# First layer of a four-layer graph network: sums carried across tiles inside the message stage, rows scattered during the node stage

## The edit

The carry across tiles is done in the message stage on the transposed sums: each tile's 96 x 125 sums get the last column of the tile before, where the target goes on. The table `agg1` is filled by scatters straight from `U`, issued by GpSimd in the node stage; loads of `agg1` blocks wait for as many groups as they need (`need_groups`, computed in the first stage from the sorted targets). GpSimd's two normalisation passes of the node stage become six VectorE passes and two ScalarE passes of one 96-wide row group each. `x2` is written over `x1`. In layer 2 the `dst` rows are gathered straight into `U`, one gather per tile as before, by an unrolled loop.

```diff
-    x2 = internal("x2_table", N)
+    x2 = x1[0:N, :]
...
# first stage, VectorE, after its pipeline (head_f, begun and two small transposes feed plook)
+                    v.wait_ge(s_need, 1)
+                    me.done(v.tensor_scalar(need_groups[:, :], plook[0:1, 0, 0:NB], 1.0, None, ALU.max))
...
# layer 1 message stage, ScalarE
+                            ready(act, s_m, o)
+                            free(act, s_msg, o, R)
+                            for u in range(GT):
+                                last = act.activation(C[o.slot][:, u, :], X[o.slot][:, u, :], ACT.Relu, bias=shift[o.pair()][:, u:u + 1], scale=norm[o.pair()].rstd[:, u:u + 1])
+                            last.then_inc(s_c, 1)
...
-                            act.activation(ST[o.pair()][:, :], pS[o.pair()][:, 0:GE], ACT.Copy).then_inc(s_sumc, 1)
...
# layer 1 message stage, VectorE
-                            same_target(v, S[at.slot], ROW[at.slot], at.n).then_inc(s_same, 1)
+                            v.tensor_tensor(S[at.slot][:, :, :], by_edge(ROW[at.slot][:, 1:GE + 1]), per_tile(dst_f, at.n, [EP, GT, EP]), ALU.is_equal)
+                            free(v, s_sumc, at, R)
+                            v.tensor_tensor(GO[at.slot][:, :, :], by_edge(ROW[at.slot][0:D, 1:GE + 1]),
+                                            by_edge(ROW[at.slot][0:D, 0:GE])[:, :, 0:1].to_broadcast([D, GT, EP]), ALU.is_equal).then_inc(s_same, 1)
...
-                            norm[at.pair()].apply(v, me, X[at.slot], C[at.slot], EP, GT).then_inc(s_c, 1)
-                            ready(v, s_c, at)
-                    pipeline(v, GR, 2, step, me)
-
-        carry_block(U, D, "l1")
...
-                    send(pool, agg1, H, idx, tot.s_used, s_put, pool.to_reg(N - 1))
...
+                            v.scalar_tensor_tensor(shift[at.pair()][:, :], norm[at.pair()].mean[:, :], -1.0, norm[at.pair()].rstd[:, :], ALU.mult, ALU.mult).then_inc(s_m, 1)
+                        o = at.back(3)
...
+                            for u in range(GT):
+                                kept = ST[k][:, u * EP - 1:u * EP] if u else ST[1 - k][:, GE - 1:GE]
+                                me.settle()
+                                me.done(v.scalar_tensor_tensor(ST[k][:, u * EP:(u + 1) * EP], GO[o.slot][:, u, :], kept, pS[k][:, u * EP:(u + 1) * EP], ALU.mult, ALU.add))
+                            me.settle()
+                            v.sem_inc(s_sumc, 1)
...
# node stage, SyncE
+                            groups = sp.value_load(need_groups[0:1, bass.ds(at.n, 1)], min_val=1, max_val=GR)
+                            sp.wait_ge(s_sent, groups)
+                            sp_seen(sp)
                             sp.dma_start(AG[at.slot][0:P, 0:G, :].rearrange("p g f -> p (g f)"), one_block(agg1, at)).then_inc(s_a[at.slot], 16)
...
# node stage, GpSimd
-                        pool.tensor_tensor(C[k][0:P, 0:G, :], src[at.slot][0:P, 0:G, :], over_row(T.mean, P, a, G), ALU.subtract).then_inc(s_d, 1)
...
-                        pool.tensor_tensor(C[k][0:P, 0:G, :], C[k][0:P, 0:G, :], over_row(T.rstd, P, a, G), ALU.mult).then_inc(s_c, 1)
...
+                    for g in range(GR):
+                        for t in range(GT * g, GT * g + GT):
+                            pool.indirect_dma_start(agg1, bass.IndirectOffsetOnAxis(ap=end_i[:, t:t + 1], axis=0), U[:, t, 0:D], None,
+                                                    bounds_check=top, oob_is_err=False).then_inc(s_put[g % R], 16)
+                        if g >= 2:
+                            landed_group(g - 2)
...
# node stage, ScalarE, at the end of its step
+                            for g in range(G - ACT_G, G):
+                                last = act.activation(C2[b.pair()][0:P, g, :], X2[b.slot][0:P, g, :], ACT.Identity, bias=shift[T][0:P, NG + g:NG + g + 1],
+                                                      scale=norm[T].rstd[0:P, NG + g:NG + g + 1])
...
# node stage, VectorE, at the start of its step
+                            for g in range(G - ACT_G):
+                                last = v.tensor_scalar(C2[b.pair()][0:P, g, :], X2[b.slot][0:P, g, :], T.mean[0:P, NG + g:NG + g + 1], T.rstd[0:P, NG + g:NG + g + 1],
+                                                       ALU.subtract, ALU.mult)
+                            last.then_inc(s_c2, 1)
...
# layer 2 message stage, GpSimd
-                    gather_both(pool, X, x2, idx, s_staged, s_b, s_gat)
+                    for g in range(GR):
+                        pool.wait_ge(s_staged, g + 1)
...
+                            pool.wait_ge(s_c, g - R + 1)
...
+                        for t in range(GT * g, GT * g + GT):
+                            pool.indirect_dma_start(U[:, t, 0:D], None, x2, bass.IndirectOffsetOnAxis(ap=dst_i[:, t:t + 1], axis=0)).then_inc(s_gat[g % R], 16)
...
-                            norm[at.pair()].apply(v, me, X[at.slot], C[at.pair()], EP, 2 * GT).then_inc(s_c, 1)
-                            ready(v, s_c, at)
+                            apply_both(v, me, norm[at.pair()], at, X[at.slot], C[at.pair()], s_t, s_c)
```

More of the change, by code:

```diff
@@ L205, in build @@
         end_i = sb("end_i", [EP, ET + AHEAD * GT], I32)
+        need_groups = sb("need_groups", [1, NB], I32)
+        need_blocks = sb("need_blocks", [1, 2, ET], I32)
         tails = sb("tails", [TC, 2, WU])
@@ L350, in build @@
             zero_h = sb("zero_h", [1, NP + HB], F16, c)
+            top_i = sb("top_i", [TC, NB], I32, c)
+            top_f = sb("top_f", [TC, NB], c=c)
+            begun = sb("begun", [TC, 2, NB], c=c)
+            head_i = sb("head_i", [TC, 2], I32, c)
+            head_f = sb("head_f", [TC, 1], c=c)
             deg_i = sb("deg_i", [NP, 2, HI], I32, c)
@@ L387, in build @@
             s_cols, s_turned, s_ints, s_keyed = sem("rows_as_floats"), sem("rows_turned"), sem("indices_ready"), sem("keys_ready")
+            s_begun, s_need = sem("groups_begun"), sem("needs_summed")
             s_hot, s_deg, s_table = sem("hot_ready"), sem("degrees_added"), sem("degree_table_ready")
@@ L481, in _ @@
                     pool.iota(spare_i[:, :], pattern=[[EP, GT]], base=N, channel_multiplier=1).then_inc(s_const, 1)
+                    pool.iota(top_i[:, :], pattern=[[BLK, NB]], base=BLK, channel_multiplier=0).then_inc(s_begun, 1)
+                    pool.iota(head_i[:, 0:1], pattern=[[0, 1]], base=0, channel_multiplier=1).then_inc(s_begun, 1)
                     pool.memset(eps_col[:, :], LN_EPS).then_inc(s_const, 1)
@@ L641, in _ @@
                     pipeline(pe, GR, 1, step)
+                    pe.wait_ge(s_begun, 3)
+                    pe.wait_ge(s_deg2, GR)
+                    for h in range(2):
+                        pe.matmul(plook[0:1, 0, 0:NB], head_f[:, :], begun[:, h, :], start=(h == 0), stop=(h == 1))
+                    for h in range(2):
+                        last = pe.matmul(plook[0:1, 1, h * TC:(h + 1) * TC], rows_f[:, 1, h, EP - 1:EP], ident[0:TC, 0:TC], start=True, stop=True)
+                    last.then_inc(s_need, 1)
                 @block.vector
@@ L789, in _ @@
                     pipeline(v, GR, 2, step, me)
+                    v.wait_ge(s_begun, 2)
+                    me.done(v.tensor_copy(top_f[:, :], top_i[:, :]))
+                    me.done(v.tensor_scalar(head_i[:, 1:2], head_i[:, 0:1], GT - 1, None, ALU.bitwise_and))
+                    me.settle()
+                    me.done(v.tensor_scalar(head_f[:, :], head_i[:, 1:2], 0.0, None, ALU.is_equal))
+                    for h in range(2):
+                        me.done(v.tensor_scalar(begun[:, h, :], top_f[:, :], rows_f[:, 1, h, 0:1], None, ALU.is_gt))
+                    me.settle()
+                    v.sem_inc(s_begun, 1)
                     v.wait_ge(s_first, 32)
@@ L801, in _ @@
                     me.done(v.tensor_scalar(end_i[:, 0:ET], dnext_f[:, :], float(SKIP), None, ALU.add))
+                    v.wait_ge(s_need, 1)
+                    me.done(v.tensor_scalar(need_groups[:, :], plook[0:1, 0, 0:NB], 1.0, None, ALU.max))
+                    me.done(v.tensor_copy(need_blocks[:, 1, :], plook[0:1, 1, 0:ET]))
+                    me.settle()
+                    me.done(v.tensor_scalar(need_blocks[:, 1, :], need_blocks[:, 1, :], 10, None, ALU.logical_shift_right))
+                    me.settle()
+                    me.done(v.tensor_scalar(need_blocks[:, 0, :], need_blocks[:, 1, :], 1.0, None, ALU.add))
                     v.wait_ge(s_w, NW)
@@ L916, in send @@
                 pool.wait_ge(s_put[k], 16 * GT * ((GR - 1 - k) // R + 1))
-        lo = ExitStack()
-        U = sb("l1_U", [EP, ET, D], c=lo)
+        hi = ExitStack()
+        U = sb("edge_rows", [EP, ET, WU], c=hi)
         with ExitStack() as c:
@@ L929, in build @@
             S = [sb(f"l1_same{k}", [EP, GT, EP], c=c) for k in range(R)]
-            ROW = [sb(f"l1_row{k}", [EP, GE], I32, c) for k in range(R)]
+            GO = [sb(f"l1_goes_on{k}", [D, GT, EP], c=c) for k in range(R)]
```

(172 more changed lines are left out.)

10 lines of the change are left out of this document (3 added, 7 removed).

## The computation

```python
h = relu(layernorm(x))                       # before every layer
# layer 0: x = x + degree-normalised sum of h over edges        (x1)
# layer 1:                                                      (x2)
w   = relu(edge_attr_17 @ W1.T + b1) @ W2.T + b2
agg = segment_sum(w * h[src], dst, N)
x   = x + relu(h @ Ws.T + bs + agg @ Wn.T + bn)
# layer 2: node MLP of h, edge MLP, message MLP of (h[src], h[dst], edge), each with batch norm;
#          segment_sum over dst
# layer 3: attention scores of edges, segment_sum over dst
```

## Where the time went without the edit

| what | before |
|---|---|
| timed runs, median of 3 (lowest to highest) | 4267.24 us (4251.23 to 4269.46) |
| profiled execution, its own time | 4261.86 us |
| span of its trace | 4260.1 us |
| PE / VectorE / ScalarE / GpSimd busy over the span | 78% / 69% / 35% / 64% |

### Its profile

One profiled execution on the slowest core, in us unless ns is written; L12 is line 12 of the kernel. 1 busy time (PEld: TensorE's weight loads), 2 busy tenths in 40 slices (PEclk: granted clock), 3 DMA queues, 4 the chain that ended last, 5 costly groups with the idle time before them and its releaser, 6 DMA issues. The chain is left out here.

```text
span 4260.1 us, 73118 instructions
## 1 busy us (share of the span) xinstructions
PE 3308.5 (78%) x18955; PEld 2649.8 (62%) x18955; DVE 2919.9 (69%) x10809; ACT 1475.8 (35%) x2976; POOL 2732.6 (64%) x2022
## 2 busy tenths in 40 slices
PE   6668887858986538999998588888889958787654
PEld 1357766636675536666665365555589957776653
DVE  8868888846653227888887566666667758886654
ACT  0012222213320007888887344444400016665000
POOL 3687777868868863334343677776557775553787
PEclk9878887868765559999999667777755558988555
DMA  9555655663321115666665688888633332221222
GB/s 321 136 100 119 121 120 110 120 55 77 76 43 28 27 53 182 214 214 208 216 212 169 164 224 226 230 226 222 187 67 82 82 81 73 76 70 36 65 59 45
DMA packets 588378, 547.13 MB, mean 128 GB/s; under 512 B 431941, under 2 KB 477779, under 8 KB 587472
## 3 DMA queue, kind: packets, MB, share of 16 engines
q1 hardware_dynamic: 377645, 383.37, 31.8%
q0 software_dynamic: 185600, 85.32, 12.2%
q10 hardware_dynamic: 24994, 77.00, 5.4%
HBM read 334.90 MB, written 249.89 MB: 137 GB/s over the span
## 5 line engine op out<-in xcount | busy, mean ns | idle before, releaser
L1442 POOL DMA_INDIRECT l_x<-x_table,l_idx x400 | 512.8, 1282 | 214.6 <-issue 112.3
L521 POOL DMA_INDIRECT x_table<-l_tot,l_to x200 | 403.7, 2019 | 111.7 <-issue 56.7
L1212 POOL TENSOR_TENSOR n_c<-n_x,n_mean 128x768 f32<-128x768 f32 x98 | 143.9, 1468 | 450.6 <-DVEq L1367 450.6
L616 PEld LDWEIGHTS l_plook<-deg_h,l_hot 128*125 128x125 f16 x3200 | 317.9, 153 | 96.1 <-issue 95.7
L1846 POOL DMA_INDIRECT l_x<-out_dram,l_idx x200 | 249.7, 1249 | 178.3 <-issue 170.6
L616 PE MATMUL l_plook<-deg_h,l_hot 128*125 128x196 f16 x3200 | 326.9, 270 | 45.9 <-DVE l_sq L734 32.2
L1768 POOL DMA_INDIRECT out_dram<-l_U,end_i x200 | 263.3, 1317 | 137.5 <-issue 128.8
L503 POOL DMA_INDIRECT l_x<-in_x_dram,dst_i x200 | 249.1, 1245 | 139.9 <-DMA l_x<-in_x_dram,dst_i 75.2
L912 POOL DMA_INDIRECT out_dram<-l3b_o,l3b_idx x200 | 250.2, 1251 | 116.4 <-issue 109.1
L912 POOL DMA_INDIRECT agg_table<-l1b_h,l1b_idx x200 | 254.4, 1272 | 87.1 <-issue 86.5
L970 POOL DMA_INDIRECT l_x<-x_table,l_idx x200 | 253.0, 1265 | 68.5 <-issue 56.7
(11 more groups left out here) (281 smaller groups left out, 8941.4 us busy)
## 6 DMA issues: line engine op xcount, KB each, us to landing
n_x<-x_table SPq DMA_DIRECT2D x194, 384.0 KB
x_table<-in_x_dram SPq DMA_DIRECT2D x16, 2343.8 KB
n_ag<-agg_table SPq DMA_DIRECT2D x97, 384.0 KB, 4.0
x_table<-n_x SPq DMA_DIRECT2D x97, 384.0 KB
f_table<-n_f ACTq DMA_DIRECT2D x97, 384.0 KB
n_ft<-f_table SPq DMA_DIRECT2D x97, 384.0 KB
out_dram<-n_x SPq DMA_DIRECT2D x97, 384.0 KB
agg_table<-zeros ACTq DMA_DIRECT2D x48, 768.0 KB, 4.2
```

The costliest lines, as they stand in the source:

```text
L521: pool.indirect_dma_start(x1, bass.IndirectOffsetOnAxis(ap=to[g % R][:, u:u + 1], axis=0), TOT[g % R][:, u, :], None, compute_op=ALU.add). ...
L616: last = pe.matmul(plook[0:EP, u, k * LH:(k + 1) * LH], H[:, k, j, u * EP:(u + 1) * EP], deg_h[:, s, j, :], start=(j == 0 and s == 0), sto ...
L1442: pool.indirect_dma_start(X[at.slot][:, h * GT + u, :], None, table, bass.IndirectOffsetOnAxis(ap=idx[at.slot][:, h, u:u + 1], axis=0)).th ...
```

## Forecast, written ahead of the run

Gathers bound the first message stage; PE, ScalarE and VectorE, all near 7 us a block, the node stage. 4262 - 333 + 10 + 60 + 10 - 5 = 4004 us, adjusted to 3995; 8 in 10 between 3930 and 4080.

## Timing with the edit

The edit saved 0.7% of the run time.

| what | before | after |
|---|---|---|
| timed runs, median of 5 (lowest to highest) | 4256.6 us (4251.23 to 4269.46) | 4227.17 us (4226.05 to 4240.68) |
| ratio to before, 95% interval | | 0.993 (0.9906 to 0.9954) |
| span of the profiled execution | 4260.1 us | 4238.9 us |
| first statistics of the node stage | at 1586.0 us | at 1255.4 us |
| first gather of the second layer | at 2357.3 us | at 2325.8 us |

The kernel is faster by 0.7%, some 30 us, where about 270 us were forecast. The stage that was deleted is indeed gone: the node stage begins 330.6 us earlier. It then takes 299 us longer. What is left at the second layer's first gather, 31.5 us, is the gain.

A forecast was written before the change was run, and what follows sets the result against it.

The forecast's parts named there:

- The deleted stage: First layer's carry stage, 1247 to 1580 us, set by GpSimd scatters: all on the path, so deleting it saves 333 us.
- The carry inside the message stage: First message stage, bound by gathers: VectorE gains a compare and four dependent steps, loses two passes; 10 us added.
- The node stage: Moved normalisation passes bring PE, ScalarE and VectorE near 7 us; 8 us a block expected, 98 x 0.6 = 60 us added.
- The way to lose that it named: Node stage's single-buffered PE, ScalarE, VectorE loop closes, VectorE's passes making 11.5 us a block: about 4340 us; slower given 0.03.
- First wait for scatters: Node stage: scatters should stay ahead of the blocks, but the first wait for them costs about 10 us.
- Second message stage: Second layer: still 400 gathers, but buffers freed earlier and some index copies gone; 5 us less.

## Afterwards

### Why the prediction was wrong

The forecast was 3995 us, 3930 to 4080; the time was 4227 us.

- **The deleted stage, 333 us: right.** The node stage's first statistics start 330.6 us earlier.
- **The carry inside the message stage, 10 us: right, and a little dear.** Gathers still set that stage; by its windows it took 326 us before (921 to 1247) and 328 us after (925 to 1253). The four dependent VectorE steps cost 68.3 us in all, 1.37 us a group of about 6.3 us, and the added compare 0.67 us a group, against two passes of 1.12 us together removed; they went into time that VectorE had spent waiting for gathers (92.6 us in all before, 33.5 after).
- **The node stage, 0.6 us a block: wrong, and this is the step that failed.** It said that the moved passes bring all three engines to about 7 us a block, "so I expect 8 us a block". That sums each engine's work and assumes that the order in which the engines wait for each other does not matter. A block took 10.33 us, 2.91 more than before.
  - Of this, 0.75 us a block is what the change costs without the order, the moved work above all: with ScalarE's two passes put ahead of its eight, and the same work done, a block took 8.17 us against 7.42 before. VectorE was then 93% busy. The forecast of 0.6 was a fair size for it, though VectorE's passes had been priced too low (six at 0.25 us, 1.5 us, not 1.0).
  - The other 2.16 us a block comes with the order, as waiting and as a lower clock of TensorE. **The main cause of the missing gain is that ScalarE does its share of the second normalisation last in its step, while PE needs it first in its next step and ScalarE itself begins its next step by copying out what PE makes of it.** Putting these two passes first, and nothing else, brought 4227 down to 4008 us, 219 us. Moving them to VectorE brought 4042 us, although VectorE then did more; moving two more of VectorE's passes to the same late place made it 4374 us, 147 us slower.
  - Before, GpSimd made the second normalisation beside ScalarE's passes and nothing of it stood in ScalarE's queue. The change's diff shows the new place in a line: the block stands behind the eight passes.
- **The way to lose that it named** was a loop of PE, ScalarE and VectorE. A loop did close, but not through VectorE's passes, which ended 1.4 us before ScalarE's two: VectorE idled 2.3 us a block.
- **First wait for scatters, 10 us: about right.** From the first statistics of `x1` to the first of `x2` took 26.1 us (1255.4 to 1281.5) against 18.3 before (1586.0 to 1604.3). Later the scatters stay ahead: with the two passes put first, 30 blocks passed in 240 us beside them, 8.0 us each, and 8.1 without them.
- **Second message stage, 5 us less: not seen.** From its first gather to the next stage's first matmul it took 749.5 us before (2357.3 to 3106.8) and 752.6 after (2325.8 to 3078.4); with the two passes put first it took 746.4. No gain or loss shows.

The Trainium skill, "PSUM — Partial Sum Buffer", section "Engine vs sequencer instructions", says that the queues of ScalarE, VectorE and GpSimd are strictly first in, first out. The trace agrees: the two passes, whose inputs were ready, started at 1904.01 us, as the eight ahead of them (1901.14 to 1904.10) came to their end.

How the 2.16 us split between plain waiting and TensorE's lower clock can be estimated from single blocks. In the changed kernel's node stage the granted clock was 0.85, a mix of both levels (1.2 and 2.4 GHz); with the two passes put first it was 1.00. Of 87 blocks of the changed kernel between 1320 and 2230 us, counted from square root to square root, 11 had their sixteen transposes at 273 to 275 ns each on average, as at the full clock, and lasted 9.5 us; in the other 76 the transposes averaged 336 to 422 ns, and all 87 together lasted 10.4 us on average. With the two passes put first a block lasted 8.1 us. So about 1.4 us is the wait and about 0.9 us the clock, 2.3 us together over these blocks. What stays open is how far the clock would recover if the wait were only shortened: no run changed one without the other.

### What to carry to other kernels

When work moves from an idle engine to one that takes part in a software pipeline, price its place in the queue and not only its length: ask which engine wants the result first, and what that engine's answer holds up. Put what the consumer's next step begins with ahead of what it wants later; here 0.8 us of work in the wrong place cost 2.2 us a block, and swapping two blocks of code gave 219 us. The mark of such a ring, in which engines wait for each other in turn, was here a stage that became longer while all its engines became less busy, with idle time of the same length, 2.2 to 2.3 us a block, on three of them.

### What the runs showed of the hardware that was not expected

- The waiting lowered TensorE's granted clock as well: 0.85 in the changed kernel's node stage, 0.78 with four passes in the late place, 1.00 with the two passes put first. In the changed kernel PE stood still 2.2 to 2.3 us before the sixteen transposes of every block from 1700 to 2000 us. In 25 of these 29 blocks the transposes then averaged 338 to 420 ns, in four 273 to 275 ns; the length of that one wait does not tell which. With the two passes put first PE waited 1.3 us on average, 1.4 at most, before the second eight, and the median transpose of the stage took 273 ns, not 421.
- VectorE's passes of the second normalisation are slower while GpSimd issues scatters: 395 ns on average from 1300 to 1540 us in the changed kernel, 324 ns when the scatters are done, the longest 781 ns. The statistics of the same width stayed at 243 ns. The Trainium skill, "SBUF — State Buffer", section "🔬 SBUF: two separate sides", says that VectorE, in its two-port modes or with two inputs in SBUF, shares one pair of ports with GpSimd, and that whichever starts first holds it for a whole instruction. The trace agrees in that only some VectorE operations are slowed; whether these passes run in such a mode no run here shows. With ScalarE's two passes put first the slower passes cost no time, 8.0 us a block with scatters and 8.1 without.
